# One root for two norms, an earlier sigmoid, and a wait left out, in the last two stages of a Perceiver kernel

## The diff under test

In the last stage the two norms are made with one root: since the mean of z * z is var / (var + 1e-5), the combined factor is 1 / sqrt(var * (1 + 1e-6) + 1e-11). The centred row is first multiplied by the RMS weight and then by that factor. In the delta stage beta's logits, its sigmoid and a Silu whose result is not used come ahead of the first unit. In `experts` the first gate product waits for `centred` (the router's logits less their maximum) only where both share a bank.

```diff
@@ class OwnNorm, vector
+        if not self.rms:
             ... (as before: one root)
+        nc.vector.tensor_scalar(self.var[:], self.mv[:, 1:2], 1.0 + RMS_EPS, RMS_EPS * LN_EPS, ALU.mult, ALU.add).then_inc(self.var_ready, 1)
+        dve.wait_ge(rms_w_loaded, 16)
+        st(nc.vector.scalar_tensor_tensor(self.nx[:], x[:], self.mv[:, 0:1], self.rms_w[:], ALU.subtract, ALU.mult))
         dve.wait_ge(self.std_ready, 1)
         st(nc.vector.reciprocal(self.std[:], self.std[:]))
-        st(norm)
-        st(nc.vector.tensor_tensor(self.sq[:], self.nx[:], self.nx[:], ALU.mult))
-        st(nc.vector.tensor_reduce(self.mv[:, 0:1], self.sq[:], X, ALU.add))
-        nc.vector.tensor_scalar(self.var[:], self.mv[:, 0:1], 1.0 / D, 1e-6, ALU.mult, ALU.add).then_inc(self.var_ready, 1)
-        dve.wait_ge(self.std_ready, 2)
-        st(nc.vector.reciprocal(self.std[:], self.std[:]))
-        dve.wait_ge(rms_w_loaded, 16)
-        nc.vector.scalar_tensor_tensor(self.nx[:], self.nx[:], self.std[:], self.rms_w[:], ALU.mult, ALU.mult).then_inc(self.nx_ready, 1)
+        nc.vector.tensor_scalar(self.nx[:], self.nx[:], self.std[:], None, ALU.mult).then_inc(self.nx_ready, 1)
@@ experts, tensor, gate_up(u)
-                    if u == 0:
+                    if u == 0 and misc is gu_ps[0]:
                         pe.wait_ge(centred, 1)
@@ delta_rule, tensor
+                beta_logits()
                 for u in range(len(UNITS)):
...
-                    if u == 1:
-                        beta_logits()
@@ delta_rule, scalar
+                act.wait_ge(beta_in, 1)
+                nc.scalar.activation(beta[:], beta[:], ACT.Sigmoid).then_inc(beta_ready, 1)
+                nc.scalar.activation(norm.std[:], norm.std[:], ACT.Silu)
                 for u, (m, s) in enumerate(UNITS):
...
-                    if u == 1:
-                        act.wait_ge(beta_in, 1)
-                        nc.scalar.activation(beta[:], beta[:], ACT.Sigmoid).then_inc(beta_ready, 1)
```

More of the change, by code:

```diff
@@ L39 @@
 LN_EPS = 1e-5
+RMS_EPS = 1e-6
 BANK = 512
@@ L168, in __init__ @@
         if rms:
-            self.sq = env.sb(ctx, f"{tag}_sq", [C, D])
             self.rms_w = env.sb(ctx, f"{tag}_rms_w", [C, D])
@@ L178, in vector @@
         st(nc.vector.bn_aggr(self.mv[:], self.stats[:]))
-        nc.vector.tensor_scalar(self.var[:], self.mv[:, 1:2], LN_EPS, None, ALU.add).then_inc(self.var_ready, 1)
+        if not self.rms:
+            nc.vector.tensor_scalar(self.var[:], self.mv[:, 1:2], LN_EPS, None, ALU.add).then_inc(self.var_ready, 1)
+            dve.wait_ge(self.std_ready, 1)
+            st(nc.vector.reciprocal(self.std[:], self.std[:]))
+            nc.vector.tensor_scalar(self.nx[:], x[:], self.mv[:, 0:1], self.std[:], ALU.subtract, ALU.mult).then_inc(self.nx_ready, 1)
+            return
+        nc.vector.tensor_scalar(self.var[:], self.mv[:, 1:2], 1.0 + RMS_EPS, RMS_EPS * LN_EPS, ALU.mult, ALU.add).then_inc(self.var_ready, 1)
+        dve.wait_ge(rms_w_loaded, 16)
+        st(nc.vector.scalar_tensor_tensor(self.nx[:], x[:], self.mv[:, 0:1], self.rms_w[:], ALU.subtract, ALU.mult))
         dve.wait_ge(self.std_ready, 1)
         st(nc.vector.reciprocal(self.std[:], self.std[:]))
[L182 to L185, removed]
-        st(norm)
-        st(nc.vector.tensor_tensor(self.sq[:], self.nx[:], self.nx[:], ALU.mult))
-        st(nc.vector.tensor_reduce(self.mv[:, 0:1], self.sq[:], X, ALU.add))
-        nc.vector.tensor_scalar(self.var[:], self.mv[:, 0:1], 1.0 / D, 1e-6, ALU.mult, ALU.add).then_inc(self.var_ready, 1)
-        dve.wait_ge(self.std_ready, 2)
-        st(nc.vector.reciprocal(self.std[:], self.std[:]))
-        dve.wait_ge(rms_w_loaded, 16)
-        nc.vector.scalar_tensor_tensor(self.nx[:], self.nx[:], self.std[:], self.rms_w[:], ALU.mult, ALU.mult).then_inc(self.nx_ready, 1)
+        nc.vector.tensor_scalar(self.nx[:], self.nx[:], self.std[:], None, ALU.mult).then_inc(self.nx_ready, 1)
     def tensor(self, pe, bank):
@@ L203, in scalar_root @@
         nc = self.env.nc
-        for n in range(2 if self.rms else 1):
-            act.wait_ge(self.var_ready, n + 1)
-            nc.scalar.activation(self.std[:], self.var[:], ACT.Sqrt).then_inc(self.std_ready, 1)
+        act.wait_ge(self.var_ready, 1)
+        nc.scalar.activation(self.std[:], self.var[:], ACT.Sqrt).then_inc(self.std_ready, 1)
     def scalar_copy(self, act, bank):
```

## The program it belongs to

```python
# stage 5: gated delta rule (per core: one batch row, 64 steps)
q = silu(dwconv(x @ Wq)); k = silu(dwconv(x @ Wk)); v = silu(dwconv(x @ Wv))
a = sigmoid(x @ Wa + ba)
beta = sigmoid(x @ Wb + bb)                     # [b, t, 16]
o = delta_scan(q, k, v, a, beta)                # serial over t
o = layernorm(o) * sigmoid(x @ Wg)
x = x + o @ Wo
# stage 6: experts with a shared expert
z = (x - mean(x)) / sqrt(var(x) + 1e-5)         # the residual's norm
h = z * rsqrt(mean(z * z) + 1e-6) * rms_weight  # the block's own norm
probs = softmax(h @ router_w); top 2 of 8, renormalised
y = sum_e w_e * (silu(h @ w_gate[e]) * (h @ w_up[e])) @ w_down[e]
x = x + y + (silu(h @ sw_gate) * (h @ sw_up)) @ sw_down
```

## Baseline

| | |
|---|---|
| median of 3 runs | 1332.59 us (1332.51 to 1333.21) |
| the profiled execution | 1339.59 us, span 1337.9 us (slowest core) |
| mean granted TensorE clock of its core | 0.935 |
| PE busy | 1212.6 us (91%) |
| DVE busy | 907.5 us (68%) |
| ACT busy | 404.3 us (30%) |
| delta stage's norm begins | 1111.77 us |
| last stage's norm begins | 1293.28 us |
| last instruction of the chain that ended last begins | 1333.31 us |

### One profiled run, no edit

One profiled execution on the slowest core, in us unless ns is written; L12 is line 12 of the kernel. 1 busy time (PEld: TensorE's weight loads), 2 busy tenths in 40 slices (PEclk: granted clock), 3 DMA queues, 4 the chain that ended last, 5 costly groups with the idle time before them and its releaser, 6 DMA issues. The chain is left out here.

```text
span 1337.9 us, 17949 instructions; the slowest of 8 cores (1327.8 to 1337.9 us)
## 1 busy us (share of the span) xinstructions
PE 1212.6 (91%) x6691; PEld 786.2 (59%) x6691; DVE 907.5 (68%) x1719; ACT 404.3 (30%) x621; POOL 396.3 (30%) x356
## 2 busy tenths in 40 slices
PE   6899999999989997999799999979999967977657
PEld 5576576675676785757576666724555552356522
DVE  6567577576586697547875545859999963688831
ACT  2231121121121131212131112106999963710011
POOL 2332232222222332212222222204666631232100
PEclk9899999999999998999899999969999998987769
DMA  9786786777655436313288883648888768893000
GB/s 263 234 243 190 220 271 208 230 236 233 182 139 194 131 110 223 96 48 103 86 279 277 267 262 92 203 135 300 275 293 284 247 213 302 281 295 125 1 5 4
DMA packets 151398, 260.27 MB, mean 195 GB/s; under 512 B 14664, under 2 KB 75208, under 8 KB 151184
## 3 DMA queue, kind: packets, MB, share of 16 engines
q1 hardware_dynamic: 130864, 207.29, 50.1%
q10 hardware_dynamic: 20448, 51.83, 11.6%
HBM read 206.50 MB, written 52.59 MB: 194 GB/s over the span
## 5 line engine op out<-in xcount | busy, mean ns | idle before, releaser
L347 PE MATMUL banks<-kv_w_hi,kv_ctxT_hi 128*128 128x512 f32 x808 | 342.0, 423 | 29.2 <-POOL kv_ctxT_lo L408 16.1
L347 PE MATMUL banks<-kv_w_hi,kv_ctxT_lo 128*128 128x512 f32 x808 | 323.0, 400 | 0.0
L347 PE MATMUL banks<-kv_w_lo,kv_ctxT_hi 128*128 128x512 f32 x808 | 322.6, 399 | 0.0
L423 POOL TENSOR_TENSOR kv_kn<-kv_kn,kv_ks 128x512 f32<-128x512 f32 (+1 forms) x101 | 106.4, 1053 | 416.1 <-DVE kv_kn L467 416.1
L347 PEld LDWEIGHTS banks<-kv_w_hi,kv_ctxT_hi 128*128 128x128 f32 x808 | 156.0, 193 | 95.3 <-issue 49.6
L408 POOL TENSOR_TENSOR kv_ctxT_lo<-kv_ctxT,kv_ctxT_hi 128x512 fp32r<-128x512 f32 (+1 forms) x101 | 131.6, 1303 | 214.9 <-ACT kv_ctxT_hi L379 214.8
L347 PEld LDWEIGHTS banks<-kv_w_hi,kv_ctxT_lo 128*128 128x128 f32 x808 | 155.9, 193 | 36.0
L347 PEld LDWEIGHTS banks<-kv_w_lo,kv_ctxT_hi 128*128 128x128 f32 x808 | 156.6, 194 | 28.7 <-issue 1.1
L459 DVE TENSOR_TENSOR kv_kn<-banks,kv_bias 128x512 f32<-128x512 f32 (+1 forms) x101 | 69.4, 687 | 133.1 <-PE banks L347 133.0
L401 ACT COPY kv_kT<-banks 128x512 f32<-128x512 f32 (+1 forms) x101 | 59.0, 584 | 250.4 <-PE banks L364 250.2
L1513 PE MATMUL banks<-common,qT 64*128 64x512 f32 (+1 forms) x416 | 122.8, 659 | 8.6 <-DVE common L1525 7.0
(11 more groups left out here) (392 smaller groups left out, 1557.8 us busy)
## 6 DMA issues: line engine op xcount, KB each, us to landing
kv_ctxT<-ctxT SPq DMA_DIRECT2D x50, 512.0 KB, 7.9
v_d<-kv_values SPq DMA_DIRECT2D x25, 1024.0 KB, 5.1
k_d<-kv_kT SPq DMA_DIRECT2D x50, 512.0 KB, 6.2
common<-ctxT SPq DMA_DIRECT2D x24, 1024.0 KB, 10.9
common<-ctx ACTq DMA_DIRECT2D x48, 512.0 KB
common<-k_d SPq DMA_DIRECT2D x44, 512.0 KB, 4.6
common<-v_d ACTq DMA_DIRECT2D x22, 544.0 KB, 5.2
common<-L_ffn_Wg SPq DMA_DIRECT2D x8, 1024.0 KB, 8.0
```

Of the source, the lines that this page charges most:

```text
L347: last = self.env.nc.tensor.matmul(bank, a[:, c, :], b[:, c, f], start=c == 0 and m == 0, stop=c == ND - 1 and m == 2)
L423: nc.gpsimd.tensor_tensor(heads, heads, repeat(self.ks[j % 2][0:n, 0, :].rearrange("p (h a) -> p h a", a=1), 2, HD), ALU.mult).then_inc(se ...
```

## A guess before measuring

It took TensorE fed by ScalarE to bound the delta stage's projection loop. The loop's 3.6 us plus the last stage's 0.4 made 4.0, giving 1328.6 from 1332.6; it predicted 1328.4 us, range 1326.3 to 1330.6.

## Timing with the edit

Change in run time: -0.28%.

| | before | after |
|---|---|---|
| median | 1332.59 us | 1328.46 us (1327.73 to 1330.88, 10 runs) |
| ratio of the runs | | 0.9972, 95% interval 0.9962 to 0.9982 |
| profiled execution, span of its slowest core | 1339.59, 1337.9 us | 1328.05, 1326.3 us |
| PE busy / DVE busy / ACT busy (core 7 before, core 5 after) | 1212.6 / 907.5 / 404.3 us | 1207.9 / 906.4 / 402.3 us |

The change made the kernel faster by 0.28%. The profiled executions overstate it: in the one before, the delta stage's norm began at 1111.2 us (median of the cores), in the one after at 1102.0, and these 9 us lie ahead of both edits. Three stretches behind that point of the trace tell where the gain lies. Each is worked out per core from the starts of the instructions named; the median of the eight cores stands first, the lowest and highest behind it.

A forecast was written before the change was run, and what follows sets the result against it.

The forecast's parts named there:

- The idle time of 2.9 us and 1.7 us for the clock that falls behind it: Delta stage's projection loop: removing TensorE's wait for ScalarE's copy and keeping the clock up saves 4.6 us on TensorE.
- Beta's logits now delay the first unit by some 0.3 us net: Delta stage, ahead of the projection loop: computing beta's logits first costs the first unit some 0.3 us net.
- VectorE's sums become the next limit and may hold back about 0.7 us: Delta stage's loop: VectorE's convolution sums, near 4 us a unit, become the next limit and may hold back about 0.7.
- The 3.6 us carried for the loop: Delta stage's projection loop: 3.6 us saving carried into the sum, after 4.6 us on TensorE and the counted objections.
- The scan is serial and keeps it: Scan behind the delta stage's projection loop: being serial, it keeps the loop's 3.6 us.
- The shorter norm, about 0 saved since the weight lands at 1296.6: Last stage: RMS weight lands at 1296.6, so the norm ends at 1298.15 against 1298.16 before; about 0 saved.
- The skipped wait, 0.62 us of which 0.4 stay: Last stage: gate products start without the 0.62 us wait for the maximum; the clock's rise takes some back, leaving 0.4.

The follow-up runs named there:

- the early weight: Full change with the last stage's RMS weight loaded in the delta stage into an idle tile; executions took 1364.65 to 1369.55 us.
- the second run of beta's edit alone: Kernel before with only beta's logits, sigmoid and unused Silu ahead of the first unit, rerun for its time: 1327.98 us against 1332.11, ratio 0.9968.

## Review

### Why the prediction was right, and which terms of it were off

**Main cause: ScalarE's table loads between the units of the delta stage's projection loop.** Before, beta's sigmoid stood between two Silus, so ScalarE loaded three tables of 1.28 us in the loop. It is the engine that hands TensorE its next unit, with no slack to spare, and so the two loads ahead of one copy came through to TensorE as 2.9 us of idle time; the third was mostly hidden behind slower products, as told below. The kernel before, slowest core (start us, us, engine line op):

```profile
1132.84 1.28 ACT L2239 ACT_TABLE_LOAD   x1
...
1136.08 0.22 ACT L2271 ACTIVATE dr_beta<-dr_beta 64x16 f32<-64x16 f32 x1
1136.20 0.56 ACT L2257 COPY early<-banks 128x512 f32<-128x512 f32 x1
...
1140.00 1.28 ACT L2239 ACT_TABLE_LOAD   x1
```

The sigmoid's own load stands between the first two rows. With sigmoid and loads ahead of the first unit, where ScalarE waits anyway, TensorE has no gap there. This edit alone, on the kernel before, took 1327.98 us against 1332.11, ratio 0.9968; the full change has 0.9972. With only the sigmoid put back in its old place (logits still early) TensorE's idle time of 2.92 us and the whole stretch of 58.1 to 59.0 us came back on the four cores whose clock was not lower throughout. Two loads put back, with a sigmoid that nothing waits for, gave a stretch of 56.2 us and a ratio of 0.9994. The stretch grows with the number of loads:

```
table loads between the units       norm to first row product, us       kernel / kernel before
0 (full change)                     54.0 (53.3 to 56.9)                 0.9972
1 (no unused Silu)                  54.4 to 55.8, cores 0 to 3          0.9976
2 (unused Sigmoid added)            56.2 (56.0 to 57.4)                 0.9994
3 (sigmoid in its old place)        58.1 to 59.0, four cores            no usable time
3 (kernel before)                   58.1 (57.6 to 59.0)                 1
```

In the full change six cores took 53.3 to 54.5 us; the two above that ran three units at a granted clock of 0.81. For two loads the kernel's time gives back more of the gain than the stretch does, and that difference stays open.

The Trainium skill, "ScalarE: Activation LUTs", section "What ACT_TABLE_LOAD costs", gives a load as about 1283 ns, which the traces' 1.28 us match; it adds about 1380 ns of drain for every switch, 2.66 us in all. The traces here don't show the second part: with the sigmoid in its old place the load started 0.02 us after the Silu's end and the sigmoid 0.02 us after the load's, and one load alone in the loop made a gap of 1.40 us.

Point by point:

- **The idle time of 2.9 us and 1.7 us for the clock that falls behind it.** The sum is right, but most of the second term was put down to the wrong cause. It was read from the slowest core, where sixteen products behind the gap took 5.35 us instead of 3.65. On core 7 of the same execution the clock stayed up behind a gap of 2.83 us, and the third table load, hidden behind slow products elsewhere, became a gap of its own. Its timeline, TensorE, kernel before:

```profile
1136.23 0.66 PE L2070 MATMUL banks<-ident,early 128*128 128x128 f32 x4 [2.83 <-ACT early L2257]
1136.82 3.65 PE L2108 MATMUL banks<-dr_w_out,drn_nxT 128*64 128x512 f32 x16
1141.89 0.66 PE L2070 MATMUL banks<-ident,early 128*128 128x128 f32 x4 [1.42 <-ACT early L2257]
```

  From the start of the transposition behind the gap to the start of the next it took 5.65 us here, 5.86 to 5.87 us on three cores whose clock fell, 6.10 to 6.12 us on the other four, and 4.21 to 4.22 us on the six cores at the high clock after the change. With two loads put back and the clock up on every core it was 5.64 us. So 1.4 us of this term are the third load, and the slower products add only 0.2 to 0.5 us to it.
- **"Beta's logits now delay the first unit by some 0.3 us net."** Right in kind, and about right in size. It shows only between cores whose clock rose at the same point of the first unit and that ran nothing at the level of 0.81. Where it rose late (first sixteen products 6.4 to 6.6 us), the loop's first transposition began 13.3 us behind the norm's start before and 13.7 us after, and the second 17.9 us both times. Where it rose early (5.0 to 5.3 us), the first began at 11.6 to 11.9 us before and at 12.5 to 12.7 us after, and the second at 16.3 to 16.5 and at 16.7 to 16.9 us. So the logits cost 0.4 to 0.9 us ahead of the first unit, and since they no longer stand between the first two transpositions, nothing or some 0.4 us of it is left.
- **"VectorE's sums become the next limit and may hold back about 0.7 us."** They did not: TensorE's only wait in the loop after the change is 0.76 us ahead of the seventh transposition, and it was 0.75 us before.
- **The 3.6 us carried for the loop** were 4.2 in the median of the cores. Between cores whose clock rose at the same point and that ran nothing at 0.81, the stretch fell from 59.0 to 54.5 us (late) and from 57.6 to 57.9 down to 53.3 to 53.5 us (early), some 4.5 us in both. The miss is the 0.7 us held back for VectorE. On cores 4 and 5 three units at a granted clock of 0.81, 4.36 to 4.43 us each instead of 3.65, pull the median down.
- **"The scan is serial and keeps it."** Right: 122.5 us before and after.
- **The shorter norm, about 0 saved since the weight lands at 1296.6.** Right in mechanism: VectorE waits 2.19 us for the transfer, and with the weight loaded a stage earlier the norm's stretch fell from 4.7 to 2.49 us. The transposition behind the norm came 0.22 us earlier (4.94 to 4.72 us), since the transfer takes 2.8 us on most cores; the 3.0 us were read on the core where it took longest. To the end of the kernel it is about 0 after all: with the shorter norm but without the skipped wait, norm to the last addition's end took 40.70 us in the median, and 40.72 us before, while single cores differ by 0.8.
- **The skipped wait, 0.62 us of which 0.4 stay.** Right in size. The products start 0.78 us earlier, since they no longer wait for the logits' end either, and 0.38 stay; the rest comes back because more of the first 32 products run at the low clock (all 32 take 9.72 us in the median instead of the 9.32 with the wait put back).

The predicted 1328.4 us and the measured 1328.46 us agree more closely than the terms do, and that is luck: 0.7 us were held back for a limit that didn't come, the loop gave 4.2 us in the median instead of 3.6, and a clock level that the sum didn't have held up some cores.

### What to carry to other kernels

Here a function that needed another table cost ScalarE two loads where it stood between uses of a common one; look for ACT_TABLE_LOAD on the engine that feeds TensorE, move the odd function to where ScalarE waits anyway, and let an unused call of the next function draw its load out of the loop. Don't put slower products behind a gap of TensorE down to the clock alone before looking at another core: slow products can hide a further wait, which appears once the clock stays up. Before shortening a chain of small instructions, see when its operands land: here four VectorE instructions fewer only uncovered 2.2 us of wait for a transfer issued too late.

### What the runs showed of the hardware

Whether the clock falls at a gap is not settled by the gap alone. Behind gaps of 1.40 and 1.53 us a unit took 3.65 us, the high level (2.4 GHz). Behind 2.2 to 2.9 us in the kernel before, one core stayed at the high level, three took 5.35 us for the unit, and four were slow from the transposition on (1.12 us instead of 0.66) but up again sooner (4.63 to 4.79 us):

```profile
1134.79 1.12 PE L2070 MATMUL banks<-ident,early 128*128 128x128 f32 x4 [2.94 <-ACT early L2257]
1135.83 4.77 PE L2108 MATMUL banks<-dr_w_out,drn_nxT 128*64 128x512 f32 x16
```

These are core 1's rows. The core that stayed up, core 7, had run units ahead of the gap at the level of 0.81 told below, but so had core 6, which fell behind a gap of 2.21 us. A window of the slowest core before (us; busy time and count of PE, PEld, DVE, ACT, POOL; granted clock; DMA share; GB/s):

```profile
1137.00:1142.70 5.70, 5.70 (x21) 1.69 (x20) 3.76 (x6) 4.87 (x11) 0.00 (x0) 0.70 1.01 369
```

A mean of 0.70 is a stretch at the low level (1.2 GHz) and the rest at the high one.

Between the two levels the traces show a granted clock of 0.81, in long stretches of full work. The kernel after, slowest core, same columns, delta stage:

```profile
1120.00:1125.00 5.00, 5.00 (x23) 1.68 (x20) 3.95 (x8) 3.47 (x10) 0.00 (x0) 0.81 1.01 323
...
1133.00:1137.00 4.00, 4.00 (x19) 1.28 (x19) 2.61 (x5) 1.80 (x5) 0.00 (x0) 1.00 1.00 348
```

and the kernel with the early weight, core 0, its last stage:

```profile
1293.00:1300.00 7.00, 6.54 (x28) 2.06 (x26) 0.61 (x2) 0.76 (x2) 0.00 (x0) 0.81 0.00 0
```

At this clock sixteen products of the delta stage take 4.36 to 4.43 us instead of 3.65. The Trainium skill, "TensorE: Matmul & The Clock Gate", section "Part 1: The HAM clock gate", has such a third state: a peak-current limiter that takes the whole die to 13/16 of the clock, 81.2%, once three of its cores run dense matmuls. The level agrees with the rows. That it takes the whole die is not what these traces show: with the early weight cores 0, 1, 4 and 5 ran the last stage at it and cores 2, 3, 6 and 7 did not, and in the second run of beta's edit alone cores 0 and 1 ran their later units at it and cores 2 and 3 none. The cores' traces share no clock, so whether they were at these stages at the same moment is not shown. Whether a loop with fewer gaps brings this level on more often was not tried.
